# Experts stage: the shared expert's last two row tiles computed after the slots, and the choice of experts computed earlier

**Profile.** One profiled execution on the slowest core, in us unless ns is written; L12 is line 12 of the kernel. 1 busy time (PEld: TensorE's weight loads), 2 busy tenths in 40 slices (PEclk: granted clock), 3 DMA queues, 4 the chain that ended last, 5 costly groups with the idle time before them and its releaser, 6 DMA issues. The chain is left out here.

```text
span 795.1 us, 19240 instructions
## 1 busy us (share of the span) xinstructions
PE 747.8 (94%) x7245; PEld 563.5 (71%) x7246; DVE 464.6 (58%) x1113; ACT 372.8 (47%) x616; POOL 187.8 (24%) x292
## 2 busy tenths in 40 slices
PE   3899999999999998999998989999999999999994
PEld 1377777777767886455545754555799999999993
DVE  7777777767636555999964874711344444444441
ACT  4677777777633443476773323210333333333330
POOL 5400000000003443333320230165222323223232
PEclk8599999999999999999999999999999999999998
DMA  5400000000011346444466900022523233232331
GB/s 166 171 2 2 2 3 2 3 2 2 3 48 41 107 133 173 124 127 123 121 229 205 318 0 17 13 88 80 167 40 53 47 46 53 40 53 47 46 47 20
DMA packets 70545, 58.97 MB, mean 74 GB/s; under 512 B 7553, under 2 KB 62153, under 8 KB 70481
## 3 DMA queue, kind: packets, MB, share of 16 engines
q1 hardware_dynamic: 62048, 47.61, 19.6%
q0 software_dynamic: 7152, 9.38, 7.2%
q10 hardware_dynamic: 1280, 1.08, 0.4%
HBM read 35.02 MB, written 22.95 MB: 73 GB/s over the span
## 5 line engine op out<-in xcount | busy, mean ns | idle before, releaser
L1474 POOL DMA_INDIRECT out<-ex_Y,ex_to x39 | 60.6, 1553 | 166.1 <-DVE ex_Y L1749 163.0
L652 ACT ACTIVATE la_PT<-ps 128x512 f32<-128x512 f32 x128 | 69.5, 594 | 46.5 <-PE ps L553 46.1
L1214 DVE TENSOR_REDUCE fa_m<-ps 128x2 bf16<-128x512 f32 x128 | 84.2, 682 | 6.7 <-PE ps L1083 5.5
L1703 DVE TENSOR_TENSOR ex_hT<-ps,ex_sl 128x512 f32<-128x512 f32 x39 | 27.0, 691 | 99.0 <-PE ps L1540 99.0
L1184 ACT ACTIVATE fa_PT<-ps 128x1024 f32<-128x1024 f32 x64 | 65.5, 1024 | 39.5 <-PE ps L1098 39.0
L1547 PE MATMUL ps<-WD,ex_hT 128*128 x312 | 74.0, 380 | 1.6 <-DVE ex_Y L1749 0.8
L1540 PEld LDWEIGHTS ps<-ex_xT,V 128*128 128x128 f32 x640 | 74.5, 192 | 1.2 <-ACT ex_xT L1593 0.2
L1540 PE MATMUL ps<-ex_xT,V 128*128 128x128 f32 x640 | 74.8, 275 | 0.0
L1540 PEld LDWEIGHTS ps<-ex_xT,XS 128*128 128x128 f32 x608 | 70.8, 192 | 0.9
L1540 PE MATMUL ps<-ex_xT,XS 128*128 128x128 f32 x608 | 71.0, 275 | 0.0
L671 DVE TENSOR_TENSOR la_SM<-ps,la_SA 128x512 bf16<-128x512 f32 x64 | 44.3, 692 | 38.1 <-ACT la_SA L634 19.5
(11 more groups left out here) (263 smaller groups left out, 1438.3 us busy)
## 6 DMA issues: line engine op xcount, KB each, us to landing
QK<-qk_parts SPq DMA_DIRECT2D x192, 64.0 KB, 2.3
qk_parts<-pj_parts SPq DMA_DIRECT2D x16, 384.0 KB, 2.8
expert_in<-zfill SPq DMA_DIRECT2D x1, 5070.0 KB, 16.1
ex_XR<-expert_in SPq DMA_DIRECT2D x39, 130.0 KB, 2.0
WG<-in_e_gate SPq DMA_DIRECT2D x8, 512.0 KB, 6.9
WU<-in_e_up SPq DMA_DIRECT2D x8, 512.0 KB, 10.7
WD<-in_e_down SPq DMA_DIRECT2D x8, 512.0 KB, 9.9
out<-HS SPq DMA_DIRECT2D x4, 512.0 KB, 5.5
```

The source lines that it names most:

```text
L652: nc.scalar.activation(PT[:, n // 2 % 2, jh, n % 2], ps[:, 2 * (n % 2) + jh], ACT.Exp, scale=QK_SCALE).then_inc(s_exp[jh], 1)
L1214: nc.vector.reduce_max(m[:, b % 2, grp, 2 * k:2 * k + 2], ps[:, h % 2].rearrange("p (f j) -> p f j", f=2), AX.X).then_inc(s_max, 1)
L1474: nc.gpsimd.indirect_dma_start(out=outs, out_offset=bass.IndirectOffsetOnAxis(ap=to[:, n:n + 1], axis=0), in_=Y[:, n], in_offset=None, com ...
```

**Old kernel.**

| | before |
|---|---|
| median of three runs | 795.88 us (795.6 to 796.54) |
| profiled execution, its own time | 796.95 us |
| span of the profiled execution | 795.1 us |
| TensorE busy | 747.8 us (94%) |
| VectorE / ScalarE / GpSimd busy | 464.6 / 372.8 / 187.8 us |
| mean granted clock | 0.978 of full speed |

**Task.**

```python
h2 = rmsnorm(X, norm2_w).reshape(B * S, d)
probs = softmax(h2 @ router_w)
topw, topi = top_k(probs, 2)
topw = softmax(topw)
shared = silu(h2 @ sh_gate) * (h2 @ sh_up) @ sh_down
spec = sum over the two chosen e of topw_e * (silu(h2 @ e_gate[e]) * (h2 @ e_up[e])) @ e_down[e]
return X + shared + spec
```

**Change tried.**

`H2T` is laid out in pairs of row tiles. Row tiles 14 and 15 leave the fourth group, which keeps two row tiles. Their rows `HS` are stored at the start of the stage; their products (`up_late`, `down_late`) run around and behind the last slot; after the last addition the rows are fetched back, the products added, and the rows stored again. The search for the largest logits, the picks, the shares, the places and the owners are done by VectorE among the blocks of the first group, and the counting matmuls come before the second group's first block. GpSimd's scatters keep two waits on the progress of the shared expert in place of eleven.

```diff
-        g.H2T = g.V2[:].rearrange("p t h d -> p (t h d)").rearrange("p (c t) -> p c t", c=DC)
+        g.H2T = g.V2[:].rearrange("p t h d -> p (t h d)").rearrange("p (q c t) -> p q c t", c=DC, t=2 * P)
...
+        HALF = NT - 2
+        GROUPS = [slice(4 * tg, min(4 * tg + 4, HALF)) for tg in range(4)]
+        LATE = (7, 4, 6, 1)
...  sync
+                sp.dma_start(ov[:, HALF:NT], g.HS[:, HALF:NT]).then_inc(s_out, 16)
                 sp.wait_ge(s_sc, NT * 2 * 16)
...
                 for n in range(2):
                     sp.wait_ge(s_add[n], (NS + 1 - n) // 2 * 16)
+                sp.dma_start(g.HS[:, HALF:NT], ov[:, HALF:NT]).then_inc(s_back, 16)
+                for k in range(2):
+                    sp.wait_ge(s_last, k + 1)
+                    sp.dma_start(ov[:, HALF + k], g.HS[:, HALF + k]).then_inc(s_out, 16)
+                sp.wait_ge(s_out, 16 * 7)
...  gpsimd
-                        if k % 3 == 0:
-                            pool.wait_ge(s_act_, min(FC + 2 + k // 3, 4 * FC))
+                        if k == 10:
+                            pool.wait_ge(s_act_, 2 * FC - 1)
+                        elif k == 21:
+                            pool.wait_ge(s_act_, 2 * FC + 2)
...
-                pool.wait_ge(s_out, 64)
+                pool.wait_ge(s_out, 80)
...  tensor
+                def up_late(f):
+                    if f == FC - 1:
+                        pe.wait_ge(s_si, NS - 1)
+                    for k, w in enumerate((SG, SU)):
+                        for cc in range(DC):
+                            last = mm(ps[:, LATE[f], k * 2 * P:(k + 1) * 2 * P], w[:, cc, f * P:(f + 1) * P], g.H2T[:, HALF // 2, cc],
+                                      start=cc == 0, stop=cc == 1)
+                    last.then_inc(s_hid, 1)
+
+                def down_late():
+                    for k in range(2):
+                        for f in range(FC):
+                            if k == 0:
+                                pe.wait_ge(s_act_, 4 * FC + f + 1)
+                            last = mm(ps[:, 3 - k, 0:D], hidS[:, f, k * P:(k + 1) * P], SD[:, f], start=f == 0, stop=f == FC - 1)
+                        last.then_inc(s_y, 1)
...
                 up(0, range(FC))
+
+                pe.wait_ge(s_m, 2)
+                memf = mem[:].rearrange("p e t -> p (e t)")
+                mm(ps[:, 7, 0:P], befB[:], memf, start=True, stop=True)
+                mm(ps[:, 7, P:2 * P], ones[:], memf, start=True, stop=True).then_inc(s_cnt, 1)
...
                 trip(NS // 2 - 1, False)
+                up_late(0)
                 down_slot(NS - 1, 0, expert_of(pe, NS - 1))
+                for f in range(1, FC):
+                    up_late(f)
+                down_late()
...  scalar
-                    if n == FC:
+                    if n == FC - 1:
                         act.wait_ge(s_d, 1)
                         A(es[:], es[:], ACT.Exp).then_inc(s_e, 1)
                         act.wait_ge(s_dd, 1)
...
                 gate(NS - 1, 0)
+                for f in range(FC):
+                    n = 4 * FC + f
+                    act.wait_ge(s_hid, n + 1)
+                    act.wait_ge(s_act_, n - 1)
+                    A(sil[:, n % 2, 0:2 * P], ps[:, LATE[f], 0:2 * P], ACT.Silu).then_inc(s_sil, 1)
...  vector
+                largest(0)
+                V.memset(ones[:], 1.0).then_inc(s_m, 1)
+                do(V.memset(zer[:], 0.0))
+                hid(0, 512)
+                largest(1)
+                hid(1, 512)
+                picks()
+                hid(2, 512)
+                shares()
+                hid(3, 512)
+                places()
+                chosen()
+                owners()
+                for tg in range(1, 4):
+                    acc(tg - 1)
                     for f in range(FC):
-                        n = tg * FC + f
...
+                        hid(tg * FC + f, 512 if tg < 3 else 2 * P)
...
+                hid_late(0)
                 keep_y(NS - 1, 0, NS // 2 * 16)
+                for f in range(1, FC):
+                    hid_late(f)
+                dve.wait_ge(s_back, 16)
+                for k in range(2):
+                    dve.wait_ge(s_y, 4 + k + 1)
+                    V.tensor_tensor(g.HS[:, HALF + k], ps[:, 3 - k, 0:D], g.HS[:, HALF + k], ALU.add).then_inc(s_last, 1)
```

More of the change, by code:

```diff
@@ L1322, in turned @@
                     act.wait_ge(s_htc, i + 1)
-                    nc.scalar.activation(g.H2T[:, :, bass.ds(i * GC, GC)], hT[:], ACT.Copy).then_inc(s_h2, 1)
+                    nc.scalar.activation(g.H2T[:, bass.ds(i, 1)].rearrange("p o c t -> p (o c) t"), hT[:], ACT.Copy).then_inc(s_h2, 1)
                     act.wait_ge(s_h2, i + 1)
@@ L1400, in experts @@
     s_sc = sem("ex_scattered")
+    s_back, s_last = sem("ex_back"), sem("ex_last")
     s_add = [sem("slot_added" + n) for n in names(2)]
@@ L1440, in _ @@
                     sp.dma_start(XR[:, n], g.xs[n * P:(n + 1) * P]).then_inc(s_x[n], 16)
-                for tg in range(4):
+                for tg, at in enumerate(GROUPS):
                     sp.wait_ge(s_acc, tg + 1)
-                    sp.dma_start(ov[:, 4 * tg:4 * tg + 4], g.HS[:, 4 * tg:4 * tg + 4]).then_inc(s_out, 16)
+                    sp.dma_start(ov[:, at], g.HS[:, at]).then_inc(s_out, 16)
                 def load_slot(s, n):
@@ L1492, in up @@
                             pe.wait_ge(s_act_, n - 1)
+                        q = slice(2 * tg, GROUPS[tg].stop // 2)
+                        w_ = (q.stop - q.start) * 2 * P
                         for w, bk in ((SG, 2 * (n % 2)), (SU, 2 * (n % 2) + 1)):
                             for cc in range(DC):
-                                last = mm(ps[:, bk], w[:, cc, f * P:(f + 1) * P], g.H2T[:, cc, tg * 512:(tg + 1) * 512], start=cc == 0, stop=cc == 1)
+                                last = mm(ps[:, bk, 0:w_].rearrange("p (q t) -> p q t", t=2 * P), w[:, cc, f * P:(f + 1) * P], g.H2T[:, q, cc],
+                                          start=cc == 0, stop=cc == 1)
                         last.then_inc(s_hid, 1)
+                def up_late(f):
[4 more added lines that the diff above has]
+                            last = mm(ps[:, LATE[f], k * 2 * P:(k + 1) * 2 * P], w[:, cc, f * P:(f + 1) * P], g.H2T[:, HALF // 2, cc],
+                                      start=cc == 0, stop=cc == 1)
+                    last.then_inc(s_hid, 1)
[6 more added lines that the diff above has]
+                        last.then_inc(s_y, 1)
                 def down(tg):
@@ L1501, in down @@
                         pe.wait_ge(s_acc, tg)
-                    for k in range(4):
+                    for k in range(GROUPS[tg].stop - 4 * tg):
                         for f in range(FC):
@@ L1514, in _ @@
                     down(tg)
[L1515 to L1520, removed]
                     if tg < 3:
@@ L1581, in _ @@
                         act.wait_ge(s_act_, n - 1)
-                    A(sil[:, n % 2], ps[:, 2 * (n % 2)], ACT.Silu).then_inc(s_sil, 1)
+                    w_ = 512 if n < 3 * FC else 2 * P
+                    A(sil[:, n % 2, 0:w_], ps[:, 2 * (n % 2), 0:w_], ACT.Silu).then_inc(s_sil, 1)
                 def keep_up(s, n):
@@ L1626, in acc @@
                     dve.wait_ge(s_y, tg + 1)
-                    V.tensor_tensor(g.HS[:, 4 * tg:4 * tg + 4], ps[:, 4:6].rearrange("p a (k d) -> p (a k) d", d=D),
-                                    g.HS[:, 4 * tg:4 * tg + 4], ALU.add).then_inc(s_acc, 1)
+                    at = GROUPS[tg]
+                    V.tensor_tensor(g.HS[:, at], ps[:, 4:4 + (at.stop - at.start) // 2].rearrange("p a (k d) -> p (a k) d", d=D),
+                                    g.HS[:, at], ALU.add).then_inc(s_acc, 1)
                 V.memset(sl[0:1, 0, 0:1], 0.0).then_inc(s_yk, 1)
@@ L1634, in largest @@
                 def largest(f):
-                    for t in range(f * NT // FC, (f + 1) * NT // FC):
+                    for t in range(f * NT // 2, (f + 1) * NT // 2):
                         do(V.max(v8[:, t], g.LG[:, t]))
@@ L1647, in picks, with shares @@
                                            fx[:, :, n:n + 1].to_broadcast([P, NT, E]), ALU.is_equal))
-                    V.memset(ones[:], 1.0).then_inc(s_m, 1)
-                    do(V.memset(zer[:], 0.0))
                     do(V.tensor_copy(befB[:], before[:]))
                     V.tensor_tensor(mem[:].rearrange("p e t -> p t e"), g.pick[:, 0], g.pick[:, 1], ALU.add).then_inc(s_m, 1)
+                def shares():
                     dve.wait_ge(s_e, 1)
@@ L1710, in keep_gate, with hid, hid_late @@
                     V.tensor_copy(own[n][:, 0].rearrange("p c f -> p (c f)"), flatG[:, bass.ds(e, DC * F)]).then_inc(s_wg, 1)
-                for tg in range(4):
-                    for f in range(FC):
-                        n = tg * FC + f
[L1715 to L1733, removed]
+                def hid(n, w_):
+                    dve.wait_ge(s_sil, n + 1)
```

(13 more changed lines are left out.)

**Forecast.** TensorE was taken to set the pace around the change. 10.3 us off the front, less 6.0 for the round trip and 0.2 for a stall, was summed to 4.1 us and 791.6 us, between 789.6 and 794.0.

**After the run.** About level: a run takes 0.25% less time than it did.

The changed kernel takes 794.11 us (median of 18 runs, 792.3 to 795.58) against 795.88 us before (18 runs): a ratio of 0.9975, 95% interval 0.9969 to 0.9982. That is 1.8 us faster, where 791.6 us (4.3 us faster) was forecast.

What follows compares the result with a forecast made beforehand.

Steps and rivals of the forecast that it cites:

- About 10.3 us of matmuls leave the front: Shared expert before the slots: up matmuls of 6.9 us and down matmuls of 3.5 us leave, all on the path.
- The scatters start some 12 us earlier and end near 547 us, so TensorE stays the bound: GpSimd's 32 scatters in the front, 1.27 us apart, need 41 us and give way early enough for the gain to count.
- The late Silu: First group: exponentials ahead of the fourth Silu may stall the first down product up to half a microsecond; 0.2 us counted.
- The round trip at the end: Behind the last addition: fetch 2.8 us, store 2.2 us, sums and issue 1 us, together 6 us added.
- The late matmuls end about as the fetch lands: Kernel's end: late work of 10.3 us fills idle TensorE; the last product may come one microsecond later for nothing.

**Why the prediction was wrong: the work left the front, but the scatters held up TensorE's signals.**

The measured outcome, 794.11 us against 795.88 us before where 791.6 us was forecast, is the sum of a large gain, of a stall that takes most of it back, and of an end that costs far less than was reckoned. The main cause of the small gain is the stall: runs of scatters on GpSimd, now almost without pauses, delay TensorE's signals to VectorE and ScalarE, and that costs 8.6 us of the front, the stretch from the start of the stage to the first slot's matmuls (84.46 us, and 75.85 us with most scatters left out).

- *About 10.3 us of matmuls leave the front.* Right, but for 0.1 us: half of the 7.17 us of down products is 3.6 us, where 3.5 us was counted. With 24 of the 32 scatters left out, the changed kernel goes from the start of the stage to the first slot in 75.85 us, against 86.54 us before: 10.7 us less.

- *The scatters start some 12 us earlier and end near 547 us, so TensorE stays the bound.* The scatters did (first issue 10.7 us earlier, last issue at 547.26 us); the conclusion is the step that failed. The prediction priced the scatters by their own length and asked only whether they end in time. It did not ask what the waits between them, eleven before and two now, did besides. The first of the two waits left was met before GpSimd reached it, so that 21 scatters ran on end. TensorE's results of 524.89 and 528.33 us were taken at 531.90 and 531.99 us. TensorE stood idle for 5.45 us and then ran eight matmuls at half the clock, 3.0 us more. Instead of 10.3 us, the front gave 2.1 us (86.54 to 84.46 us).

  That the scatters are the cause is shown from both sides. The two waits alone, put into the kernel before in place of its eleven, made it 20.4 us slower (816.25 against 795.9 us), with signals up to 20.2 us late. The changed kernel with 24 of its 32 scatters left out took 786.57 us, with no late signal. Other waits did not cure it: with three or two waits that do pause GpSimd, the first stall went and another came in the last run of 12 scatters (793.06 and 792.38 us). The kernel before paused its scatters around the ends of the down products; with the same runs moved under those products, one of its signals came 3.3 us late. None of the schedules tried that keep all 32 scatters kept the gain.

  The Trainium skill ("Perfetto Trace Analysis", section "Tensor Engine Instruction") says that a matmul's end in the profile is computed from its size, and that its signal goes out once PSUM has acknowledged the writes. The trace agrees as far as it can: mostly the signal's taker starts 0.04 us behind the recorded end, here 7.0 us. A matmul row's end is therefore no proof that its result was to be had; whether the result or only its signal came late, these rows do not show. The scatters' own transfers were over by 530 us, 1.9 us before the signals came.

- *The late Silu may stall the first down product by up to half a microsecond.* It did not: those products start at 497.35 us, as the block before them ends.

- *The round trip at the end, two row tiles fetched back, added to and stored, adds 6 us.* Its parts were sized well (fetch 2.6 us for 2.8, store 1.8 us for 2.2, sums 0.8 us), but the term was mis-sized: it counted them as if the kernel before had ended with the landing of its last addition. It ended with the drain of GpSimd's queue, 7.4 us after that addition's issue and 3.6 us after its landing. From the last addition to the end, 7.6 us became 9.3 us; the round trip alone, added to the kernel before, cost 2.2 us (798.11 us). That error of about 4 us hid, by luck, half of the other.

- *The late matmuls end about as the fetch lands.* Right: they end at 789.64 us, and the sums, which wait for the fetch, start at 789.79 us.

The profiled executions add up: stage started 0.7 us earlier (at 480.43 us before, but at 479.30 and 479.64 us in two kernels with the same earlier stages, so this is not shown to come from the change), front 2.1 us, the first two slots 1.2 us (10.55 to 9.36 us from their first matmul to the next pair's, which no run took apart), end -1.7 us: 2.3 us, which is 795.1 less 792.8. The time of an execution outside its span grew by 0.4 us (1.85 to 2.24 us in these two, and alike in the other runs of either kernel), which no term foresaw and no run explains. The terms of the forecast, 10.3 less 6.0 less 0.2, give 4.1 us and so 791.8 us, not the 791.6 us that it names. Its 4.3 us met 1.8 us: two wrong terms of opposite sign, not one small one.

**What to carry to other kernels.**

Before a wait is dropped because the waiter is not the bottleneck, ask what else it spaced out: here GpSimd's scatters with pauses of 3.7 and 5.8 us among them left TensorE's signals on time, and without them, signals came up to 20.2 us late. A wait that is met before it is reached makes no pause. Look in the waits for a releaser that the profile cannot name, and compare a matmul's end with its taker's start. Price work at the end against what really closes the kernel, here the drain of GpSimd's queue, and not against the last landing.

**What the runs showed of the hardware.**

- GpSimd's indirect scatters, issued every 1.27 us without a pause, delayed TensorE's signals by up to 20.2 us (32 scatters on end in the kernel before), while a signal of ScalarE reached VectorE within 0.03 us in the same stretch. The scatters themselves kept their pace. What the signals wait behind is not shown by any run here.
- At the end of the block GpSimd's queue needed 7.2 to 7.4 us from its last indirect addition until it was drained (5.7 us in the kernel with 8 scatters), though the addition's own row lasts 1.55 us and its landing came after 3.7 us. The Trainium skill ("Perfetto Trace Analysis", section "Summary: the profiler window per engine type") says that the profile of such a DMA ends when its descriptors are made, not when the data has moved; the 1.55 us and 3.7 us agree with it.
- Behind 5.45 us without a matmul the granted clock stood at 0.50 (1.2 of 2.4 GHz) in the window of 534 to 536 us, and was back at 1.00 from 540 us on.
